# Two tiles of h through one full transpose, and projected on two halves of TensorE's rows

## The diff under test

For h of layers 0 to 2 one transpose takes two neighbouring tiles, 128 x 128, in place of two transposes of 128 x 64. `hT` is then 128 x 256 instead of 64 x 512: the even tile of a pair lies on partitions 0 to 63, the odd one on 64 to 127. The projections are as many as before; the even tile's uses rows 0 to 63 of TensorE's array, the odd tile's rows 64 to 127, each with its copy of the weights, and the two go to different PSUM banks. For that `rhs` lies twice in SBUF: the loads of `w` and `mlp_w` are issued twice, and the small matmul that makes its two v, u columns runs twice. The sum over nodes of h then lies on 128 partitions, and the matmul of the mean contracts over 128. The input h (layer -1 in the code) is turned and projected as before.

```diff
-        hT = sb("hT", [C, BW], F32)
+        hT = sb("hT", [P, BW // 2], F32)
...
-        rhs = sb("rhs", [C, LAYERS, RW], F32)
+        rhs = sb("rhs", [P, LAYERS, RW], F32)
...
+        def made_of(layer, k, half):
+
+            made = ps[:, k, 1:3, 0:2 * RW].rearrange("p b (i c) -> p b i c", i=2)
+            if half is None:
+                return made
+            return made[:, half:half + 1] if layer < 0 else made[:, :, half:half + 1]
+
+        def by_two(layer, ap, half):
+
+            if layer < 0:
+                return ap.rearrange("p (b i) c -> p b i c", i=2)
+            two = ap.rearrange("p (i b) c -> p b i c", b=2)
+            return two if half is None else two[:, :, half:half + 1]
...
-            sp.dma_start(rhs[:, :, 0:C], w).then_inc(params_in, 16)
+            for c in (slice(0, C), slice(C, P)):
+                sp.dma_start(rhs[c, :, 0:C], w).then_inc(params_in, 16)
...
-            sp.dma_start(rhs[:, :, C + 2:RW], mlp_w).then_inc(params_in, 16)
+            for c in (slice(0, C), slice(C, P)):
+                sp.dma_start(rhs[c, :, C + 2:RW], mlp_w).then_inc(params_in, 16)
...
-            pe.wait_ge(params_in, 16 * 9)
+            pe.wait_ge(params_in, 16 * 11)
...
             for l in range(LAYERS):
-                last = pe.matmul(bank(0, 3)[0:C, 2 * l:2 * l + 2], wT_sb[:, l, :], avu[:, l, :], start=True, stop=True)
+                for c in (slice(0, C), slice(C, P)):
+                    last = pe.matmul(bank(0, 3)[c, 2 * l:2 * l + 2], wT_sb[:, l, :], avu[:, l, :], start=True, stop=True)
...
-                for i in range(BT)[tt(half)]:
-                    h = H[:, (2 * pair + u) * BT + i, :] if layer < 0 else hn[:, k, i, :]
-                    last = pe.transpose(bank(k, 0)[0:C, i * P:(i + 1) * P], h, ident[:, :])
+                if layer < 0:
+                    for i in range(BT):
+                        last = pe.transpose(bank(k, 0)[0:C, i * P:(i + 1) * P], H[:, (2 * pair + u) * BT + i, :], ident[:, :])
+                else:
+                    for i in range(BT // 2) if half is None else (half,):
+                        h = hn[:, k, 2 * i:2 * i + 2, :].rearrange("p i c -> p (i c)")
+                        last = pe.transpose(bank(k, 0)[:, i * P:(i + 1) * P], h, ident[:, :])
...
-                    at = i % 2 * RW
-                    last = pe.matmul(bank(k, 1 + i // 2)[:, at + cols.start:at + cols.stop], turned_h(layer, pair, u)[:, i * P:(i + 1) * P],
-                                     rhs[:, (layer + 1) % LAYERS, cols], start=True, stop=True)
+                    if layer < 0:
+                        at = i % 2 * RW
+                        h = turned_h(layer, pair, u)[:, i * P:(i + 1) * P]
+                        last = pe.matmul(bank(k, 1 + i // 2)[:, at + cols.start:at + cols.stop], h, rhs[0:C, 0, cols], start=True, stop=True)
+                    else:
+                        at = i // 2 * RW
+                        c = slice(i % 2 * C, i % 2 * C + C)
+                        last = pe.matmul(bank(k, 1 + i % 2)[:, at + cols.start:at + cols.stop], hT[c, i // 2 * P:(i // 2 + 1) * P],
+                                         rhs[c, (layer + 1) % LAYERS, cols], start=True, stop=True)
...
-                act.activation(turned_h(layer, pair, u)[:, cols], bank(buf(u, half), 0)[0:C, cols],
+                act.activation(turned_h(layer, pair, u)[:, cols], bank(buf(u, half), 0)[rows, cols],
                                ACT.Relu if layer <= 0 else ACT.Copy, scale=1.0 if layer <= 0 else MIX,
-                               accum_out=hsum[:, (layer + 1) % 2, at:at + 1] if layer < 2 else None).then_inc(hT_ready, 1)
+                               accum_out=hsum[rows, (layer + 1) % 2, at:at + 1] if layer < 2 else None).then_inc(hT_ready, 1)
```

More of the change, by code:

```diff
@@ L131, in build @@
         factor = sb("factor", [P, 2, QC], I32)
-        hsum = sb("hsum", [C, 2, NB + 1], F32)
-        hall = sb("hall", [C, 1], F32)
-        hwide = sb("hwide", [C, P], F32)
+        hsum = sb("hsum", [P, 2, NB + 1], F32)
+        hall = sb("hall", [P, 1], F32)
+        hwide = sb("hwide", [P, P], F32)
         stats = sb("stats", [P, BT, 6], F32)
@@ L269, in build, with sum_rows @@
         hT_first = mask[:, 3, :].bitcast(F32)[0:C, 0:N].rearrange("p (b w) -> p b w", b=NB)
+        def made_of(layer, k, half):
[8 more added lines that the diff above has]
+            return two if half is None else two[:, :, half:half + 1]
+        def sum_rows(layer):
+            return P if layer else C
         def turned_h(layer, pair, u):
-            return hT_first[:, 2 * pair + u, :] if layer < 0 else hT[:, :]
+            return hT_first[0:C, 2 * pair + u, :] if layer < 0 else hT[:, :]
         def yhat(layer, j, which):
@@ L517, in sums @@
                                 pe.wait_ge(sum_ready, layer + 1)
-                                pe.matmul(bank(1, 2)[:, 0:C], hwide[:, :], rhs[:, layer, 0:C], start=True, stop=True).then_inc(mean_psum, 1)
+                                pe.matmul(bank(1, 2)[:, 0:C], hwide[0:sum_rows(layer), :], rhs[0:sum_rows(layer), layer, 0:C], start=True, stop=True).then_inc(mean_psum, 1)
                             pe.wait_ge(y_ready, layer * NG + g + 1)
@@ L574, in _ @@
                 if layer == 0:
-                    pool.wait_ge(params_in, 16 * 9)
+                    pool.wait_ge(params_in, 16 * 11)
                     pool.tensor_tensor(X[:, :, :], X[:, :, :], all_tiles(bias_sb), ALU.add).then_inc(x_biased, 1)
@@ L605, in turn_out @@
                 e = inputs_epi(pair, u) if layer < 0 else epi(layer, pair, u, half)
-                cols = slice(0, BW) if half is None else slice(half * BW // 2, (half + 1) * BW // 2)
+                rows = slice(0, C) if layer < 0 else slice(0, P)
+                cols = slice(0, BW if layer < 0 else BW // 2) if half is None else slice(half * P, (half + 1) * P)
                 act.wait_ge(turned, e + 1)
@@ L620, in project_out @@
                 act.wait_ge(projected, e + 1)
[L621 to L625, removed]
+                made = made_of(layer, k, half)
                 if layer < 2:
-                    act.copy(by_two(tiles(vu, pair, u)), made[:, :, :, C:C + 2]).then_inc(vu_ready, 1)
-                    act.copy(by_two(tiles(Wh, pair, u))[:, :, :, 0:C], made[:, :, :, 0:C]).then_inc(wh_ready, 1)
+                    act.copy(by_two(layer, tiles(vu, pair, u), half), made[:, :, :, C:C + 2]).then_inc(vu_ready, 1)
+                    act.copy(by_two(layer, tiles(Wh, pair, u), half)[:, :, :, 0:C], made[:, :, :, 0:C]).then_inc(wh_ready, 1)
             def store_u(layer, n):
@@ L834, in _ @@
             centre(1)
-            dve.wait_ge(params_in, 16 * 9)
+            dve.wait_ge(params_in, 16 * 11)
             dve.wait_ge(cleared, 4)
@@ L848, in _ @@
             dve.wait_ge(prep_psum, 2)
-            dve.tensor_copy(rhs[:, :, C:C + 2], bank(0, 3)[0:C, 0:6].rearrange("p (l k) -> p l k", l=LAYERS)).then_inc(prep_copied, 1)
+            dve.tensor_copy(rhs[:, :, C:C + 2], bank(0, 3)[:, 0:6].rearrange("p (l k) -> p l k", l=LAYERS)).then_inc(prep_copied, 1)
             centre(3)
@@ L904, in take @@
                 k = buf(u, half)
-                rows2 = slice(0, 2) if half is None else slice(half, half + 1)
                 dve.wait_ge(wh_ready if layer < 2 else projected, epi(layer, pair, u, half) + 1)
@@ L908, in take @@
                     dve.wait_ge(x_biased, 2)
-                made = ps[:, k, 1:3, 0:2 * RW].rearrange("p b (i c) -> p b i c", i=2)[:, rows2, :, C + 2:RW]
-                x4 = tiles(X, pair, u).rearrange("p (b i) c -> p b i c", i=2)[:, rows2]
+                made = made_of(layer, k, half)[:, :, :, C + 2:RW]
+                x4 = by_two(layer, tiles(X, pair, u), half)
                 dve.tensor_tensor(x4, x4, made, ALU.add).then_inc(x_added, 1)
@@ L975, in sum_of_h @@
                     dve.wait_ge(hT_ready, epi(layer, 0, 0))
-                    dve.tensor_reduce(hall[:, :], hsum[:, layer % 2, 0:NB + (layer > 0)], AX.X, ALU.add).then_inc(dve_step, 1)
+                    dve.tensor_reduce(hall[0:sum_rows(layer), :], hsum[0:sum_rows(layer), layer % 2, 0:NB + (layer > 0)], AX.X, ALU.add).then_inc(dve_step, 1)
                     dve.wait_ge(dve_step, at + 1)
-                    dve.tensor_scalar(hwide[:, :], ones[0:C, :], hall[:, :], None, ALU.mult).then_inc(sum_ready, 1)
+                    dve.tensor_scalar(hwide[0:sum_rows(layer), :], ones[0:sum_rows(layer), :], hall[0:sum_rows(layer), :], None, ALU.mult).then_inc(sum_ready, 1)
                 chain[0] += 4
```

## What the kernel has to compute

```python
h = relu(layernorm(x))
wh = h @ weight_w                                  # layer 0
e = leaky_relu((wh @ a_src)[:, None] + (wh @ a_dst)[None, :], 0.01)
x = x + softmax(where(adj > 0, e, -1e9), axis=1) @ wh + bias
h0 = relu(layernorm(x)); h = h0; outs = [h0]
for i in range(2):                                 # layers 1 and 2
    Wh = h @ W[i]
    e = leaky_relu(Wh @ L1 @ a + (Wh @ L2 @ a).T + c, 0.2)
    h = 0.2 * h0 + 0.8 * elu(softmax(where(adj > 0, e, -9e15), axis=1) @ Wh)
    outs.append(h)
x = x + concatenate(outs, axis=-1) @ mlp_w + mlp_b
```

## Where the time went without the edit

| | |
|---|---|
| median of 3 runs | 751.8 us (751.31 to 752.32) |
| profiled execution's own time | 751.93 us |
| its span in the profile | 750.1 us |
| granted TensorE clock, mean of the span | 0.96 |
| TensorE matmuls busy | 626.1 us (83%) |
| VectorE busy | 614.1 us (82%) |
| ScalarE busy | 500.7 us (67%) |
| GpSimd busy | 98.4 us (13%) |
| chain that ended last, shares | PE 51%, DVE 23%, ACT 9%, issue 8%, POOL 4%, DMA 3% |

### Its profile

How to read it: one execution, slowest core, us unless ns; L and a number is a source line. 1 busy time by engine, 2 the same in 40 slices (tenths; PEclk the granted TensorE clock), 3 DMA queues, 4 the chain that set the end, 5 groups by cost and what they waited for, 6 DMA issues and landing times.

```text
span 750.1 us, 16490 instructions
## 1 busy us (share of the span) xinstructions
PE 626.1 (83%) x6567; PEld 595.6 (79%) x6567; DVE 614.1 (82%) x1353; ACT 500.7 (67%) x879; POOL 98.4 (13%) x81
## 2 busy tenths in 40 slices
PE   3825688998888987578999999988489999999975
PEld 2614588887777977467999999978379999999975
DVE  5787999999999886398888889885599778877782
ACT  2549795997898993286466976763467675677740
POOL 2231601113113112023000111000030000000000
PEclk9999789999999999888999999999799999999998
DMA  7892788886776000000000000000000000000000
GB/s 279 311 405 97 294 295 306 305 337 257 299 293 282 17 2 16 1 2 29 2 16 15 16 17 1 16 1 16 0 16 16 23 23 7 18 23 22 9 1 15
DMA packets 15783, 76.86 MB, mean 102 GB/s; under 512 B 2586, under 2 KB 3930, under 8 KB 7514
## 3 DMA queue, kind: packets, MB, share of 16 engines
q1 hardware_dynamic: 12096, 69.46, 24.2%
q10 hardware_dynamic: 3610, 6.34, 2.7%
HBM read 74.70 MB, written 1.10 MB: 101 GB/s over the span
## 4 chain that ended last, share of the span: by engine, by line
PE 51%; DVE 23%; ACT 9%; issue 8%; POOL 4%; DMA 3%; SPq 1%; DVEq 0%; ACTq 0%; POOLq 0%
PE ps L477 47%; ACT signs L704 7%; PE ps L432 3%; DVE room L1107 3%; DVE room L1087 3%; DMA room<-adj_dram 3%; POOL small L544 2%; DVE S L998 2%; DVE mask L791 2%; PE ps L419 1%; DVE num L1012 1%; DVE hn L1047 1%; DVE Y L899 1%; DVE yf L890 1%; DVE S L1003 1%
## 5 line engine op out<-in xcount | busy, mean ns | idle before, releaser
L704 ACT ACTIVATE signs<-U,vc 128x512 int8<-128x512 f32 x640 | 402.4, 710 | 23.2 <-PE ps L432 8.0
L477 PE MATMUL ps<-Y,room 128*128 128x195 bf16 x4096 | 373.7, 252 | 44.8 <-DVE room L1087 33.3
L477 PEld LDWEIGHTS ps<-Y,room 128*128 128x128 fp8e4 x4096 | 357.5, 99 | 57.0 <-issue 40.5
L1107 DVE SCALAR_TENSOR_TENSOR room<-mask,signs 128x512 uint32<-128x512 uint32 x192 | 137.7, 717 | 35.2 <-issue 31.3
L1087 DVE SCALAR_TENSOR_TENSOR room<-mask,room 128x512 uint32<-128x512 uint32 x192 | 138.5, 721 | 0.9
L477 PE MATMUL ps<-room 128*128 128x195 bf16 x1024 | 96.2, 254 | 9.0 <-DVE room L1087 5.3
L477 PEld LDWEIGHTS ps<-room 128*128 128x128 fp8e4 x1024 | 90.8, 100 | 11.6 <-issue 6.5
L477 PE MATMUL ps<-Yodd,room 128*128 128x195 bf16 x1024 | 91.8, 250 | 6.6 <-DVE room L1087 6.0
L477 PEld LDWEIGHTS ps<-Yodd,room 128*128 128x128 fp8e4 x1024 | 89.1, 98 | 7.8 <-issue 4.1
L998 DVE TENSOR_REDUCE S<-ps 128x260 f32<-128x780 f32 (+1 forms) x54 | 44.9, 874 | 34.7 <-PE ps L477 34.7
L944 DVE TENSOR_SCALAR signs<-U,nvc 128x512 uint8<-128x512 f32 x128 | 64.7, 506 | 0.0
(11 more groups left out here) (112 smaller groups left out, 425.4 us busy)
## 6 DMA issues: line engine op xcount, KB each, us to landing
room<-adj_dram SPq DMA_DIRECT2D x64, 1024.0 KB, 6.9
U<-u_rows_dram ACTq DMA_DIRECT2D x24, 256.0 KB, 3.2
X<-x_dram SPq DMA_DIRECT2D x4, 256.0 KB, 4.0
out_dram<-X SPq DMA_DIRECT2D x7, 128.0 KB, 3.2
out_dram<-X SPq DMA_DIRECT2D x2, 64.0 KB, 1.6
rhs<-w_dram SPq DMA_DIRECT2D x1, 48.0 KB, 3.6
signs<-wT_dram SPq DMA_DIRECT2D x1, 48.0 KB, 3.2
rhs<-mlp_w_dram SPq DMA_DIRECT2D x1, 48.0 KB, 2.3
```

What stands on the lines that cost most here:

```text
L477: last = pe.matmul(bank(u, i)[:, k * PARTS * E1:(k + 1) * PARTS * E1], weights(s, which, jj, i), yhat(layer, j, k), start=(j == 0 and k == ...
L704: last = act.activation(s8[:, jj * BW:(jj + 1) * BW], urow(layer, pair, u), ACT.Sign, bias=vc[:, j:j + 1])
L1107: dve.scalar_tensor_tensor(out=slot(s, 0), in0=edges(pair, g), scalar=bit, in1=signs[:, g % TSLOTS, :], op0=ALU.bitwise_and, op1=ALU.bitwi ...
```

## Measured

The kernel now needs 1.7% less time.

| | before | after |
|---|---|---|
| median | 752.06 us (751.31 to 753.14, 4 runs) | 738.98 us (738.5 to 740.22, 4 runs) |
| ratio | | 0.9828, 95% interval 0.981 to 0.9845 |
| span of the profiled execution | 750.1 us | 737.4 us |
| TensorE matmuls busy | 626.1 us | 608.9 us |
| VectorE busy | 614.1 us | 614.1 us |

A forecast was written before the change was run, and what follows sets the result against it. The prediction took TensorE to set the pace in layers 1 and 2. Its sum was 751.8 - 5.7 (blocks) - 0.7 (copy) - 0.6 (layer ends) + 1.4 (loads) = 746.2 us, stated as 746.5 us, range 742.0 to 750.4 us.

The forecast's parts named there:

- TensorE sets the pace in layers 1 and 2 without a gap: Layers 1 and 2: the chain of waits runs through TensorE block after block, with 19.26 and 2.74 us of sums.
- The turn saves 0.18 us a block: Transposes in each block of layers 1 and 2: two full ones replace four, 0.44 us falling to about 0.26 us.
- The projection saves 0.2 us a block: Eight projection passes in each block of layers 1 and 2: 1.09 us now, counted as 0.2 us less.
- the row with half the columns: Profile row for layer 2's projection: 64 columns for 130 take 1.03 us, so weight loads, about 0.13 us each, seem to bound it.
- full overlap: Projection in a block: both row halves load and multiply at the same time, falling towards 0.6 us; kernel time 742 us.
- none (1.05 us): Projection in a block: loads still go one by one, so it stays near 1.05 us.
- Fifteen blocks of 0.38 us, 5.7 us: Blocks of layers 1 and 2 on the path: fifteen, each 0.38 us shorter through turn and projection, 5.7 us in all.
- 0.6 us at the three exposed ends of layers: Three exposed layer ends: 0.6 us less in all.
- 1.4 us lost to the two more loads at the start: SyncE's queue: two more loads ahead of the last parameter load and the adjacency, 0.559 and 0.652 us an issue, 1.4 us more.
- 0.7 us from ScalarE's narrower copy in layer 0: ScalarE's hT copy in layer 0: 0.575 us falls to 0.377 us, 0.2 us less a block, counted as 0.7 us in all.

## Looking back

### Why the prediction was wrong

The forecast was 746.5 us (range 742.0 to 750.4), from a sum with a gain of 5.6 us; the measured gain is 13.1 us (738.98 us).

The main cause of the measured gain: the projections on the upper and the lower 64 rows of TensorE run at the same time. Their passes start in pairs, and the eight passes of a block take 0.65 us instead of 1.09 us. With the halves alone taken back, full transposes and the rest kept (ScalarE then copies each turned pair in two pieces), the projection took 1.09 us again and a block of layer 1 23.30 us instead of 22.86. The kernel then took 752.74 us, no less than before the change. Of the 13.6 us that it lost against the changed kernel in the profiled executions, 8.5 lay in layers 1 and 2 and 5.1 ahead of them, where the second copy may be the cause; that was not tested. Added up over the chain of waits, faster projections are 7.0 of the 12.7 us between the profiled executions, and the turns 3.5 us.

- *TensorE sets the pace in layers 1 and 2 without a gap, so what falls out of a block falls out of the time:* right for the ten ordinary blocks. The block fell from 23.52 to 22.86 us, which is 0.22 us of turn and 0.44 us of projection, and ten blocks fell by 6.57 us.
- *The turn saves 0.18 us a block:* right in kind, 0.22 us measured (0.44 to 0.22). The forecast charged a full transpose 0.13 us, the mean of a projection's pass, where its own four transposes in 0.44 us gave 0.11; and 0.11 is what a full one took.
- *The projection saves 0.2 us a block:* this is the step that failed; it saved 0.44 us. The forecast read from the row with half the columns (1.03 us for 64 against 1.09 us for 130) that weight loads set the pace, and took this for a doubt whether halves can help, since loads might still go one by one. It then put a middle value between the full overlap that it named itself (towards 0.6 us) and none (1.05 us). Its reading of the row was good: passes started 0.11 us apart with 64 columns as with 130. But the loads of the two halves go side by side as well, so the full value came: 0.44 us. A value between two cases was priced, and one of the two came. Even so, the forecast's own figure for full overlap, 742 us, was 3 us too high, and with it the lower end of the range: that figure leaves out, among other things, what the overlap gives at the ends of layers (below).
- *Fifteen blocks of 0.38 us, 5.7 us:* the count was near, the price was not. Ten ordinary blocks gave 6.57 us and the two last blocks of layers 1 and 2 another 2.54 us, together 9.1 us.
- *0.6 us at the three exposed ends of layers:* mis-sized; they gave 2.17 us. The forecast took 0.2 us an end, as much as its figure for the copy alone. But nothing runs beside these ends, and turn, copy and projection all count: 0.31, 0.11 and 0.41 us at the last one. The granted clock was 0.50 during these projections, so a pass taken away was worth 0.21 us there, not 0.11.
- *1.4 us lost to the two more loads at the start:* about right. The last parameter landed 1.01 us later, and the two loads put alone into the kernel before made it take 753.76 us, a ratio of 1.0015 (1.0002 to 1.0027).
- *0.7 us from ScalarE's narrower copy in layer 0:* not settled. The copy's median fell from 575 to 364 ns, and layer 0 after the start was 2.98 us shorter in the profiled execution. But the stretch from the start to the first long sums of layer 1 differed by 3.1 us between two kernels that differ in the order of four projections alone (343.02 and 346.13 us), so a single profile does not price it.

Two rivals fell. The banks to which successive projections write, alternated in the kernel before, left it at 751.91 us and the projection at 1.09 us. And projections over whole rows, with zeros in the other half, kept part of the gain: 744.15 us, 23.03 us a block, 0.92 us for the projection. That is not because the overlap is worth little, but because this form, with its passes one by one, is also spared the passage between 128-row sums and 64-row projections, 0.27 us a block (23.30 less 23.03), which the kernel before and the changed kernel both pay.

### What to carry to other kernels

Where a contraction has only 64 rows, look at whether two independent ones can be laid on the two halves of the partitions: here eight passes on two halves took 0.65 us, where four on one half took 0.64 us, weight loads included, at the price of a second copy of the weights. Every run with two halves at work wrote them to different PSUM banks; whether one bank would do was not tried. When a forecast hangs on a yes or no such as whether two halves overlap, price both ends and let the range hold both in every place where it acts, the exposed ends of stages too, instead of putting a middle value into the sum. An engine's exclusive stretches are to be counted by all their steps in a row, not by the one step that the change is about, and at the clock that was granted there.

### What the runs showed of the hardware

- Passes on different row halves start 7 ns apart, and each keeps its length: 0.38 us for the first ones whether one or two start. The Trainium skill, "TensorEngine Tiling (Array Packing)", section "Key Properties", has weight loads and matmuls of different tiles run in parallel; the trace agrees, with 0.65 us for eight passes on two halves against 1.09 us on one.
- With the projections in the order lower, lower, upper, upper, two still began within the first 0.08 us, while on one half the next pass begins 0.11 us or more after the last; so a pass on the upper half does not seem to wait for the lower-half passes ahead of it in the program (the trace does not name the half of a pass). The Trainium skill, "TensorE: Matmul & The Clock Gate", section "The mechanism", has matmuls start strictly in the program's order; for these 32-bit matmuls, each in two passes, the trace does not show that.
- A turn of 128 x 128 32-bit values cost on the path what one of 128 x 64 did, 0.11 us (two in 0.22 us, four in 0.44 us).
- Going from 128-row sums to 64-row projections and back cost 0.27 us a block (23.30 us with passes one by one on 64 rows, 23.03 us on 128).
- At the ends of layers the granted clock was 0.50 during the projections, and passes on one half started 0.21 us apart; within the blocks it was 1.00, and they started 0.11 us apart.
